# A graph network's edge loop: one-hot rows built in one operation, register loads in two parts, and one bank in eight multiplied by VectorE

## What was changed

It has three parts.

- In layer one the four comparisons that make the scatter one-hots of a group (128x128 each, an int16 row in SBUF against one number per partition) become one comparison over four tiles, of a float32 row kept in PSUM against a broadcast of four numbers.
- The registers of a turn are loaded in two loads of 16, at the first and third group, in place of one load of 32. This holds for `ph` 0 to 3.
- In layers two and three (`ph` 1, 2) the second bank of the third group of each turn leaves PSUM by VectorE alone: relu and product with xg in one instruction per tile. ScalarE and GpSimd skip that bank.

```diff
+        iota_p = H[:, BANK // 2:BANK // 2 + P]
...
+        def on_dve(ph, u, b):
+            return ph in (1, 2) and (u, b) == (2, 1)
...
                 for b in range(2):
+                    if on_dve(ph, u, b):
+                        continue
                     if ph < 3:
                         pool.wait_ge(s_wr, bank_no(ph, t, u, b) + 1)
                     last = product(pool, u, 2 * b, 2 * b + 2)
...
                     act.wait_ge(s_pprod, n - UN + 1)
+                    if on_dve(ph, u, 1) and positive(fused_no(ph, t)):
+                        act.wait_ge(s_fused, fused_no(ph, t))
...
                     for b in range(2):
-                        matrices(ph, t1, v, b)
+                        if not on_dve(ph, v, b):
+                            matrices(ph, t1, v, b)
...
-                for q in range(GT):
-                    last = V.tensor_scalar(ohd[:, k, q, :], iota_i[:, 0:P],
-                                           dplace[:, bass.ds((UN * t.i + u) * GT + q, 1)], None, ALU.is_equal)
-                last.then_inc(s_oh, 1)
+                tiles = bass.ds((UN * t.i + u) * GT, GT)
+                V.tensor_tensor(ohd[:, k, :, :], iota_p.unsqueeze(1).to_broadcast([P, GT, P]),
+                                dplace[:, tiles].unsqueeze(2).to_broadcast([P, GT, P]), ALU.is_equal).then_inc(s_oh, 1)
+
+            def fused(ph, t, u, b):
+                n = group_no(ph, t, u)
+                dve.wait_ge(s_lin, 2 * n + b + 1)
+                dve.wait_ge(s_txc, n + 1)
+                if positive(n - UN + 1):
+                    dve.wait_ge(s_red, n - UN + 1)
+                for q in range(2):
+                    last = V.scalar_tensor_tensor(wr[:, u, 2 * b + q, :].rearrange("p (o i) -> p o i", o=F),
+                                                  W[b][:, HID * q:HID * q + HID].rearrange("p (o i) -> p o i", o=F), 0.0,
+                                                  xg[:, u, 2 * b + q, :].unsqueeze(1).to_broadcast([P, F, F]),
+                                                  ALU.max, ALU.mult)
+                last.then_inc(s_fused, 1)
...
                 dve.wait_ge(s_pprod, n + 1)
+                if on_dve(ph, u, 1):
+                    dve.wait_ge(s_fused, fused_no(ph, t) + 1)
...
                 if ph == 0 and behind(t, u, 0):
                     turn_places(*behind(t, u, 0))
+                if behind(t, u, 1) and on_dve(ph, behind(t, u, 1)[1], 1):
+                    fused(ph, *behind(t, u, 1), 1)
                 if behind(t, u, 3):
                     sum_in(ph, *behind(t, u, 3))
...
                     if q % 2 == 0 and behind(t, u, 1):
-                        pe.wait_ge(s_wr, bank_no(ph, *behind(t, u, 1), q // 2) + 1)
+                        t1, v = behind(t, u, 1)
+                        if on_dve(ph, v, q // 2):
+                            pe.wait_ge(s_fused, fused_no(ph, t1) + 1)
+                        else:
+                            pe.wait_ge(s_wr, bank_no(ph, t1, v, q // 2) + 1)
...
                 def step(t, u):
-                    if u == 0:
+                    if u % 2 == 0:
                         regs[0] = nc.values_load_multi_w_load_instructions(
-                            calls[0:1, bass.ds(t.i, 1), :].rearrange("a i k -> a (i k)"), engines=[mybir.EngineType.PE],
+                            calls[0:1, bass.ds(t.i, 1), u // 2, :].rearrange("a i k -> a (i k)"), engines=[mybir.EngineType.PE],
```

More of the change, by code:

```diff
@@ L186, in gnn_kernel @@
         dlt = sb("dlt", [P, NT, FAST], bf16)
-        calls = sb("calls", [1, TURNS, MULTI], i32)
+        calls = sb("calls", [1, TURNS, 2, MULTI // 2], i32)
         ohT4 = early[:, 0:2 * FAST * GE].rearrange("p (s j e) -> p s j e", s=2, j=FAST)
@@ L274, in gnn_kernel @@
         s_calls = sem("s_calls")
+        s_fused = sem("s_fused")
         s_mask = sem("s_mask")
@@ L341, in uses, with fused_no @@
             return (IT // 2 + (IT % 2 if t.par == 0 else 0)) * ph + t.half
+        def on_dve(ph, u, b):
+            return ph in (1, 2) and (u, b) == (2, 1)
         def bank_no(ph, t, u, b):
-            return 2 * group_no(ph, t, u) + b
+            return (8 * IT * ph + 8 * t.i if ph == 0 else IT * (7 * ph + 1) + 7 * t.i - (u > 2)) + 2 * u + b
+        def fused_no(ph, t):
+            return IT * (ph - 1) + t.i
         def scattered_in(r):
@@ L940, in _ @@
             link(V.scalar_tensor_tensor(key[:], key[:], float(KEY), splace[:], ALU.mult, ALU.add))
+            link(V.tensor_copy(iota_p, iota))
             V.tensor_copy(span[:], far[:]).then_inc(s_rel, 1)
@@ L947, in _ @@
                 V.tensor_scalar(dlt[:, :, j], dblk[:], float(j), None, ALU.is_equal)
-            V.tensor_copy(calls[:, :, UN * GT:], homes[:, 0:TURNS * UN * GT].rearrange("a (i k) -> a i k", k=UN * GT))
-            V.tensor_scalar(calls[:, 0:IT, 0:UN * GT],
-                            sources[:, PAD:PAD + NT].rearrange("a (i k) -> a i k", k=UN * GT),
+            V.tensor_copy(calls[:, :, :, 2 * GT:],
+                          homes[:, 0:TURNS * UN * GT].rearrange("a (i h k) -> a i h k", h=2, k=2 * GT))
+            V.tensor_scalar(calls[:, 0:IT, :, 0:2 * GT],
+                            sources[:, PAD:PAD + NT].rearrange("a (i h k) -> a i h k", h=2, k=2 * GT),
                             PIECES * F, None, ALU.mult).then_inc(s_calls, 1)
@@ L1311, in tables_of @@
                 def tables_of(a, b):
-                    return addresses([T48[:, bass.ds(source[GT * u + q] + F * c, F)]
+                    return addresses([T48[:, bass.ds(source[q] + F * c, F)]
                                       for q in range(a, b) for c in range(PIECES)])
@@ L1454, in step @@
                     if behind(t, u, 0):
-                        sources_in(ph, *behind(t, u, 0), regs[0][0:UN * GT])
+                        k = GT * (u % 2)
+                        sources_in(ph, *behind(t, u, 0), regs[0][k:k + GT])
                     before = behind(t, u, 1)
@@ L1459, in step @@
                     if behind(t, u, LAG):
-                        k = UN * GT + GT * u
+                        k = 2 * GT + GT * (u % 2)
                         scatter(ph, *behind(t, u, LAG), wide, regs[0][k:k + GT])
@@ L1498, in _ @@
                 if ph < 4:
-                    pe.wait_ge(s_wr, 2 * NG * min(ph + 1, 3))
+                    pe.wait_ge(s_wr, (8, 15, 22, 22)[ph] * IT)
                     for c in range(4):
```

## The program it belongs to

```python
def _nnconv(x, src, dst, edge_attr, Wn, bn, Wr, b, n_nodes):
    w = jax.nn.relu(edge_attr @ Wn + bn).reshape(E, f_in, f_out)
    msg = jnp.einsum('ei,eio->eo', x[src], w)
    sums = jax.ops.segment_sum(msg, dst, num_segments=n_nodes)
    cnt = jax.ops.segment_sum(jnp.ones((E,), dtype=x.dtype), dst, num_segments=n_nodes)
    aggr = sums / jnp.maximum(cnt, 1.0)[:, None]
    return aggr + x @ Wr + b
```

## Where the time went without the edit

| what | value |
|---|---|
| median of three runs | 4633.94 us (4632.28 to 4635.05) |
| profiled execution, its own time | 4634.46 us |
| its span | 4632.6 us |
| mean granted TensorE clock | 0.687 of full speed |
| layer one, 1400 to 2100 us: busy VectorE, GpSimd, TensorE, ScalarE | 639.77, 395.15, 358.09, 332.89 us of 700 |
| layer two, 2200 to 2800 us, the same | 459.73, 531.88, 388.74, 364.45 us of 600 |
| granted clock in these two stretches | 0.56 and 0.63 |

### Profiler output for the unedited kernel

One profiled execution on the slowest core, in us unless ns is written; L12 is line 12 of the kernel. 1 busy time (PEld: TensorE's weight loads), 2 busy tenths in 40 slices (PEclk: granted clock), 3 DMA queues, 4 the chain that ended last, 5 costly groups with the idle time before them and its releaser, 6 DMA issues.

```text
span 4632.6 us, 113089 instructions
## 1 busy us (share of the span) xinstructions
PE 2769.7 (60%) x27289; PEld 2136.8 (46%) x27290; DVE 3156.3 (68%) x6571; ACT 1926.7 (42%) x4779; POOL 2886.5 (62%) x2678
## 2 busy tenths in 40 slices
PE   0488888888235555554566666666555452565555
PEld 0366666666224344343455544555333331554443
DVE  9433333333169999999778777777777774777887
ACT  0233333333124444444466656666322221443443
POOL 0677777777325555555699988999799993000000
PEclk9999999999655555555566666666555555666666
DMA  1233333333545454455455544555599991332222
GB/s 27 97 127 127 127 129 127 128 127 126 58 93 141 143 140 142 141 142 141 134 159 160 163 140 146 159 158 159 173 316 318 316 313 31 80 78 68 77 77 61
DMA packets 716266, 644.99 MB, mean 139 GB/s; under 512 B 284447, under 2 KB 610972, under 8 KB 716189
## 3 DMA queue, kind: packets, MB, share of 16 engines
q1 hardware_dynamic: 676188, 515.08, 39.0%
q0 software_dynamic: 40000, 128.96, 7.7%
HBM read 433.65 MB, written 209.93 MB: 139 GB/s over the span
## 4 chain that ended last, share of the span: by engine, by line
issue 26%; POOL 20%; PE 16%; DVE 15%; DMA 9%; ACT 4%; DVEq 2%; SPq 2%; ACTq 1%; POOLq 1%
POOL work L545 12%; POOL rec_d L585 7%; PE acc L1263 4%; DVE ohd L979 4%; DVE H L988 3%; PE acc L1388 3%; PE W L1381 3%; DMA rowbuf<-dplace_d 3%; PE TX L1332 2%; DMA rec_d<-work,stage 2%; DMA rowbuf<-key_d 2%; DMA work<-rec_d 1%; ACT work L660 1%; DVE work L1018 1%; DVE early L1085 1%
## 5 line engine op out<-in xcount | busy, mean ns | idle before, releaser
L545 POOL TENSOR_TENSOR work<-work,xg 128x512 f32<-128x512 f32 x1632 | 2017.3, 1275 | 604.9 <-ACT work L660 571.5
L988 DVE TENSOR_REDUCE H<-work 128x64 f32<-128x1024 f32 x816 | 999.5, 1225 | 279.1 <-POOL work L545 265.7
L1332 PE MATMUL TX<-T,early 128*128 x9792 | 479.5, 177 | 768.1 <-issue 386.3
L585 POOL DMA_INDIRECT rec_d<-work,stage x782 | 761.3, 973 | 210.3 <-issue 195.0
L1332 PEld LDWEIGHTS TX<-T,early 128*128 128x128 bf16 x9792 | 407.7, 108 | 909.0 <-issue 488.7
L660 ACT ACTIVATE work<-W 128x512 f32<-128x512 f32 x1224 | 668.3, 606 | 28.9 <-PE W L1381 25.9
L1388 PE MATMUL acc<-work,ohd 128*128 128x147 bf16 x3264 | 527.8, 312 | 138.0 <-DVE work L1018 123.5
L1381 PE MATMUL W<-wstack,early 99*128 99x256 bf16 x2448 | 588.7, 389 | 6.2 <-ACT work L660 4.0
L1388 PEld LDWEIGHTS acc<-work,ohd 128*128 128x128 bf16 x3264 | 372.7, 137 | 246.9 <-issue 178.9
L1263 PE MATMUL acc<-w2s,early 128*128 128x256 f32 x1568 | 410.3, 408 | 10.5 <-DVE work L881 3.9
L979 DVE TENSOR_SCALAR ohd<-iota_i,dplace 128x128 bf16<-128x128 int16 x816 | 402.1, 553 | 0.0
(11 more groups left out here) (229 smaller groups left out, 3906.1 us busy)
## 6 DMA issues: line engine op xcount, KB each, us to landing
early<-gathers_d SPq DMA_DIRECT2D x408, 256.0 KB, 2.8
work<-rec_d SPq DMA_DIRECT2D x204, 512.0 KB, 4.7
ohd<-ohd_d SPq DMA_DIRECT2D x612, 128.0 KB, 2.6
gathers_d<-early SPq DMA_DIRECT2D x204, 256.0 KB, 3.5
rowbuf<-place_d SPq DMA_DIRECT2D x204, 128.0 KB, 3.4
ohd_d<-ohd SPq DMA_DIRECT2D x204, 128.0 KB, 2.3
early<-gathers_d SPq DMA_DIRECT2D x204, 128.0 KB, 4.4
rowbuf<-dplace_d SPq DMA_DIRECT2D x204, 128.0 KB, 2.9
```

The lines of the kernel that those rows point to most:

```text
L545: return eng.tensor_tensor(w, w, xi, ALU.mult)
L585: pool.indirect_dma_start(rec_d, bass.IndirectOffsetOnAxis(stage[0:m, r, k:k + 1], 0), rec32[0:m, r, k, :], None).then_inc(s_sc[r], 16)
L988: V.tensor_reduce(msg[:, u, :, :], wr[:, u, :, :].rearrange("p q (o i) -> p q o i", o=F), AX, ALU.add)\
L1332: last = T.matmul(x_out()[:, F * q:F * q + F], rows, tables[PIECES * q + c], start=(c == 0), stop=(c == PIECES - 1), skip_group_check=True)
```

## Timing with the edit

The kernel now needs 6.5% less time.

The kernel takes 4330.94 us (median of four runs, 4315.38 to 4347.81) against 4633.11 us before (4629.94 to 4635.05): a ratio of 0.9349, 95% interval 0.9312 to 0.9387.

What follows compares the result with a forecast made beforehand. VectorE was taken to bound layer one, GpSimd layers two and three. From 4634 us, 190 us for layer one and 40 us for the bank came off, nothing for the split: 4404, predicted as 4405 us, range 4310 to 4530.

Steps and rivals of the forecast that it cites:

- The old comparisons are held behind GpSimd, and a PSUM operand escapes: Layer one: four small VectorE comparisons, 2.25 us a group, mostly wait; one with a PSUM operand should take about 0.65 us.
- The place comparison inherits a wait of 0.4 us, and the pace becomes 3.5 us a group: 190 us: Layer one: the remaining small comparison may wait some 0.4 us per group; pace near 3.5 instead of 4.46 us, gaining 190 us.
- The 1.6 us of VectorE that were to be lost at most: Layer one: VectorE loses up to 1.6 us of work per group, 325 us over 204 groups, before part comes back.
- The split register loads only move time; nothing for them: TensorE's register loads, 2.6 us idle on issue a turn: splitting them only moves that time, so no gain.
- VectorE's bank gives 9.4 us a turn and 40 us in all: Layers two and three: GpSimd drops one bank in eight; a turn goes from 9.8 to 9.4 us, 40 us over 102 turns.
- Slower by a held place comparison and a held TensorE: Layer one gains nothing; TensorE loses 0.6 us a turn in layers two and three: 4695 us; chance of slower 0.04.

## Afterwards

### Why the prediction was right, and which term was wrong

Predicted were 4405 us, measured 4330.94, inside the range of 4310 to 4530 but near its lower end. The main cause is the one named: in layer one VectorE set the pace, and much of its time was comparisons held up behind GpSimd. With the four comparisons replaced by one that reads a PSUM row, and nothing else changed, the kernel fell by 222 us, from 4627.99 to 4405.89 us, all of it in layer one. With the single comparison kept and only its row put back in SBUF, 108 us of layer one came back (639.7 to 747.4 us).

It took both halves of that edit. With the register loads split in every case, layer one took 795.1 us with four comparisons from SBUF, 775.9 with four from PSUM, 747.4 with one from SBUF and 639.7 with one from PSUM: the move to PSUM alone brought 19 us, the joining alone 48 us, both together 155 us.

Layer one of six kernels can be told by one sum. In us per group of four tiles: T is layer one's time over its 204 groups; "held" is the mean of a comparison above its unheld time (0.24 us for each of four from SBUF, 0.68 us for the single one; 0.34 us for the place comparison, the int16 and bf16 comparison that stands behind them); "idle" is VectorE's wait for ScalarE; "work" is the time that a group's scatter comparisons take together unheld (0.73 us for four from SBUF, less than 4 x 0.24 as they overlap).

| layer one | T | held, scatter | held, place | idle | work | rest |
|---|---|---|---|---|---|---|
| before | 4.53 | 4 x 0.32 = 1.29 | 0 | 0.26 | 0.73 | 2.25 |
| split loads alone | 3.90 | 4 x 0.16 = 0.65 | 0.25 | 0 | 0.73 | 2.27 |
| four comparisons from PSUM | 3.80 | 0 | 0.42 | 0 | 1.11 | 2.27 |
| one comparison from SBUF | 3.66 | 0.20 | 0.51 | 0 | 0.68 | 2.27 |
| one-hots alone | 3.44 | 0 | 0.19 | 0.30 | 0.68 | 2.27 |
| after | 3.14 | 0 | 0.16 | 0 | 0.68 | 2.30 |

The rest, what is left of T (VectorE's other work, its short idle times and the layer's ends), is the same within 0.05 us in all six. So holds, idle time and the comparisons' own work account for the differences between these layers one. The table also shows why the move to PSUM brought little with four comparisons: it saved 0.65 us of their holds, but 0.38 us came back as longer work (1.11 against 0.73 us) and 0.17 us as holds of the place comparison.

Point by point:

- *The old comparisons are held behind GpSimd, and a PSUM operand escapes.* Right. From SBUF they took 234 to 1350 ns, from PSUM 333 to 344 ns, and the single one 674 to 685 ns. The Trainium skill, in SBUF - State Buffer, on who interferes with whom, has the rule: VectorE and GpSimd share a second pair of ports as an exclusive lock, and an operation with at most one SBUF input outside the two-port modes does not contend. VectorE: DVE Perf Modes, on why PSUM operands drop a tier, adds that a PSUM operand rules such a mode out. This case's trace agrees, with those spreads.
- *The place comparison inherits a wait of 0.4 us, and the pace becomes 3.5 us a group: 190 us.* Right in kind, and a little too careful. With the new comparison alone the wait was 0.19 us and the pace, by the layer's whole time, went from 4.53 to 3.44 us, and that brought 222 us. The 1.6 us of VectorE that were to be lost at most were counted too high, though: 4 x 562 ns counts the overlaps twice, and their row has 337.6 us busy for 168 groups, 2.0 us each, of which 1.3 us could go.
- *The split register loads only move time; nothing for them.* This is the step that failed, and it is most of the 74 us by which the forecast was too high. With the registers loaded at once again the kernel took 4372.89 us, 42 us more than the 4330.94 us with the split; without VectorE's own bank, the split was worth 68 us (4405.89 to 4337.65), 65 us of layer one by the profiles. TensorE's gaps are little shorter in sum (2.0 against 2.4 us a turn, which over 51 turns would be 20 us); the error was to look at the sum alone. One gap of up to 3.0 us outlasted the work in stock: in one turn TensorE stood still for 2.71 us, ScalarE then waited 3.06 us for its transposes and came late with a split part that stands behind them in its order, and VectorE, the engine that sets the pace, waited 1.51 us for that part; on average it idled 1.2 us once a turn (48.7 us in 41 turns with the new comparison alone). With two gaps of at most 1.7 us in the kernel after, that idle time is gone (0.2 us in 550 us). That their length counts and not their sum is argued from these rows: no run changed one without the other.
- *In the kernel before, the split alone* was worth 141 us (4630.4 to 4488.89), through two effects: that idle time (0.26 us a group) and shorter holds (1.29 to 0.90 us a group), since GpSimd's products come less in bursts (in 550 us, 62 bursts of two and 30 of four before, 108 of two and 18 of four with the split). With the one-hots in place the second effect has nothing left to save. This is why the parts, 222 and 141 us alone, make 290 us together (4627.99 to 4337.65).
- *VectorE's bank gives 9.4 us a turn and 40 us in all.* Half right: the turn is 9.64 us, and the two layers gave 26 us in all, 22 from the bank (33 where the registers are loaded at once). Its own price was forecast well (0.8 us; it took 0.76), though VectorE had been busy 7.8 us a turn and not 8.3 (239.4 us in 300). But one GpSimd product of 1.23 us less per turn brought no more than 0.2 to 0.3 us, because GpSimd now waits 1.01 us a turn behind ScalarE, ScalarE 2.17 us behind VectorE, and VectorE 0.99 us for the bank's matmuls. That chain is read from the trace; moving VectorE's bank to another place in its order was not tried.
- *Slower by a held place comparison and a held TensorE.* Did not come. The place comparison took over 0.16 us of 1.29 us.

So three terms were off: the comparison by some 32 us and the split by 42 to 68 us one way, the bank by 7 to 18 us the other way. The range held, but had the bank brought its 40 us, the time would have come within a few us of the lower bound.

What stays open: with the bank in VectorE, the single load of 32 had the shorter layers two and three (509.8 and 512.0 us, against 514.5 and 515.7 after), so there the split costs some 4 us a layer. The two other kernels that have both the split and the bank, with four comparisons from PSUM and with one from SBUF, took 514.1 and 516.0, and 514.2 and 516.1 us. The lower granted clock with the split, told at the end, may be the reason; no run shows it.

### What to carry to other kernels

Where VectorE's durations of one instruction spread several-fold beside GpSimd work, look at where the inputs live: one tensor moved to PSUM takes away holds that no busy share shows, but it pays in full only if the instructions do not get longer or more numerous by it: here each half of the edit alone brought 19 or 48 us, both 155 us. And try cutting the longest gap of an engine in parts even if the sum hardly falls: what counted here, as far as the rows tell, is whether the gap outlasts the stock of its consumers, above all of the engine that sets the pace. Parts that attack the same wait do not add.

### What the runs showed of the hardware

- A comparison of VectorE from SBUF waits for the GpSimd instruction that is running, not for the whole burst: in a burst of four products of 1.23 us, comparisons started at their boundaries, 1704.52 and 1705.74.
- GpSimd paid nothing visible for the comparisons that waited: that burst took 4.93 us, 1.23 us a product, as in layer two where no such comparison runs (9 products in 11.12 us). It paid where the comparison had started first: a product that started at 1715.10, during the place comparison of 1715.05, took 1.41 us, and of the 246 products of the kernel before that started from 1400 to 1950 us, 31 took over 1.35 us, each of which had started while a comparison from SBUF was running; none of the 116 that started outside one took over 1.27 us. With the single comparison of two SBUF inputs the mean of all products was 1419 ns, against 1296 with its row in PSUM.
- A hold moves on: with four comparisons from PSUM the untouched place comparison went from 342 ns (the kernel before) to 764 ns, and to 854 ns behind the single one from SBUF.
- TensorE's granted clock in the stretch from 2200 to 2800 us was 0.50 after (1.2 GHz of 2.4) at 457 us busy of 600, where before it was 0.63 at 389 us busy. In layer two the linear matmuls rose from 380 to 409 ns each. The split alone goes with it: the same stretch had 0.66 at 410 us busy in the kernel after with its registers loaded at once, and 0.50 at 444 us busy in the kernel before with the split. The means of whole profiles go the same way: 0.69 to 0.70 in the three kernels with the single load, 0.64 to 0.66 in the five with two, though TensorE's gaps are the shorter ones there (before its transposes in layer one at most 1.7 us, against 2.8 to 3.2 us in the three). So part of what the split gave may have been taken back by the clock; no run separates this.
